# Start of a four-layer kernel: small loads over two queues, context scores as a row bias and one column product, and the first FFN's rows only centred

### What does this kernel compute?

```python
def _L0_xattn_ref(x, adj, W, b):          # x: context (4, 256, 64), adj: layernorm of the rows
    si = jnp.einsum('bnd,d->bn', x, Wi[0])
    sj = jnp.einsum('bnd,d->bn', x, Wj[0])
    xij = jax.nn.sigmoid(si[:, :, None] + sj[:, None, :] + b[0])
    return P_ASEM * xij + (1.0 - P_ASEM) * adj
...
def _L0_ffn_ref(hidden_states, ...):      # hidden_states: layernorm of the new rows
    dense_in = _rms(hidden_states, rn_pre1)
    dense_out = _gelu_tanh(dense_in @ w_gate) * (dense_in @ w_up) @ w_down
    ...
    xr = _rms(x) * router_scale * ROOT
    router_logits = xr @ router_w
    probs = jax.nn.softmax(router_logits, axis=-1)
    top_w, top_i = jax.lax.top_k(probs, K)
    ...
    moe_in = _rms(hidden_states, rn_pre2).reshape(T, h)
    eo = jnp.einsum('tem,emh->teh', _gelu_tanh(g) * u, we_down)     # g, u: moe_in by we_gate, we_up
    moe_out = jnp.einsum('te,teh->th', aff, eo).reshape(b, s, h)
    ...
x = x + jnp.tanh(g_xattn[0]) * _L0_xattn_ref(ctx_512, _layernorm(x, axis=-1), L0_xattn_W, L0_xattn_b)
x = x + jnp.tanh(g_ffn[0]) * _L0_ffn_ref(_layernorm(x, axis=-1), ...)
...                                        # cross attention, self attention, second FFN
```

### What does the change do?

The loads of `ident`, `w_ij` and the five gates go from the queue of SyncE to that of ScalarE, each with its own semaphore. The context's part of the score is computed in plain fp32: two products of 2 columns each give the row terms, which become the bias of the sigmoid, and one product of 256 columns gives the column terms for both tiles, where before eight products on high and low halves gave the sum. The high and low halves of the context are made later, for the cross attention. The rows of the first FFN are centred but no longer multiplied by their factor; it goes into the scale of the Gelu, into the product with the up half, into the router's logits and into the experts' weights. The fillers ahead of the rows go from 36 to 20. The parts of the diff left out are the names of semaphores, the places in the work buffer, and the counts of later waits on `normed`; the second FFN passes the factor 1.

```diff
     sc nm ex rc pn ptr phi pv ohi wo_mm res_ready final_ready""".split()
-BUSY_ROWS, BUSY_PRODUCTS, BUSY_CROSS, BUSY_SELF, BUSY_OTHER, BUSY_MIXTURE, BUSY_ROUTER = 36, 6, (4, 5, 4, 3), 4, 3, 10, 6
+BUSY_ROWS, BUSY_PRODUCTS, BUSY_CROSS, BUSY_SELF, BUSY_OTHER, BUSY_MIXTURE, BUSY_ROUTER = 20, 6, (4, 5, 4, 3), 4, 3, 10, 6
 TABLES = 2 * S + 2 * P + XB + 5 * KT + 2
...
         ctx_rows, wij_col, zeros, sig = cf.take(2 * T, DC), cf.take(2), cf.take(S), cf.take(T, S)
-        cr.at = WORK - 4 * S
-        wi, wj = cr.pair(S), cr.pair(S)
+        ctx_whole, wj_wide, row_bias = cf.take(2 * S), cf.take(P), cf.take(T)
         cf, cr = Cut(work, 0, X_CUT), Cut(work_r, X_CUT, WORK)
...
             sp.dma_start(ctx_rows, a["ctx"].rearrange("(t p) d -> p t d", p=P)).then_inc(s["ctx_loaded"], 16)
-            sp.dma_start(ident[:, :], a["ident"]).then_inc(s["ctx_loaded"], 16)
-            sp.dma_start(wij_col, a["w_ij"]).then_inc(s["ctx_loaded"], 16)
             sp.dma_start(x[:, :, :], a["x"].rearrange("(t p) h -> p t h", p=P)).then_inc(s["x_loaded"], 16)
-            sp.dma_start(on_all[:, 0:5], a["on_all"][0:5].partition_broadcast(P)).then_inc(s["gates_loaded"], 16)
             small = slice(TABLES - 5 * KT - 2, TABLES)
...
                 squares[0] += 1
+            act.dma_start(ident[:, :], a["ident"]).then_inc(s["ident_loaded"], 16)
+            act.dma_start(wij_col, a["w_ij"]).then_inc(s["wij_loaded"], 16)
+            act.dma_start(on_all[:, 0:5], a["on_all"][0:5].partition_broadcast(P)).then_inc(s["gates_loaded"], 16)
             act.wait_ge(s["zeros_ready"], 1)
             act.activation(act_dump[:, :], zeros, ACT.Sigmoid).then_inc(s["warmed"], 1)
             act.wait_ge(s["ctx_tr"], 1)
-            copy(ctxt[0:DC, :], bank(0)[0:DC, :], s["ctx_hi"])
+            copy(ctx_whole[0:DC, :], bank(0)[0:DC, :], s["ctx_whole"])
             act.wait_ge(s["gates_loaded"], 16)
             act.activation(tgate[:, :], gates, ACT.Tanh).then_inc(s["tanh_ready"], 1)
-            act.wait_ge(s["sij"], 1)
-            act.activation(sig, bank(2).rearrange("p (t c) -> p t c", t=T), ACT.Sigmoid, bias=bias0)\
-                .then_inc(s["sig_ready"], 1)
+            act.wait_ge(s["row_bias"], 1)
+            act.wait_ge(s["column_terms"], 1)
+            for t in range(T):
+                act.activation(sig[:, t, :], bank(2, 0, S), ACT.Sigmoid, bias=row_bias[:, t:t + 1]).then_inc(s["sig_ready"], 1)
+            act.wait_ge(s["ctx_whole"], 1)
+            copy(ctxt[0:DC, :], ctx_whole[0:DC, :], s["ctx_hi"])
             act.activation(table_dump[:, 0:1], ident[:, 0:1], ACT.Gelu_apprx_tanh).then_inc(s["warmed"], 1)
...
                 copy(dst, bank(7).rearrange("p (m c) -> p m c", m=2), s["xkv_hi"])
-            def ffn(ph, func, ahead, extra=None):
+            def ffn(ph, func, ahead, row_rstd, extra=None):
                 steps = FFN[ph]
...
                         act.wait_ge(s[ph + "_hid"], HIDDEN[ph][i - 2])
+                    if i == 0:
+                        act.wait_ge(s["rstd_ready"], row_rstd[0])
                     act.activation(silu_out[:, i % 2, 0:ne, :], bank(i % 2, 0, ne * P).rearrange("p (e c) -> p e c", e=ne),
-                                   func).then_inc(s[ph + "_sil"], 1)
+                                   func, scale=row_rstd[1](t)).then_inc(s[ph + "_sil"], 1)
                     split_hi(ahead.get(i), (0,))
...
                      s["xq_act"])
-            ffn("f0", ACT.Gelu_apprx_tanh, F0_SPLITS, rows_of_moe0)
+            ffn("f0", ACT.Gelu_apprx_tanh, F0_SPLITS, (3, lambda t: st[:, 1, t:t + 1]), rows_of_moe0)
             cross_queries(OWN)
...
                 last.then_inc(s["logits"], 1)
-            pe.wait_ge(s["ctx_loaded"], 48)
+            pe.wait_ge(s["ident_loaded"], 16)
+            pe.wait_ge(s["ctx_loaded"], 16)
             for t in range(2 * T):
                 last = pe.transpose(bank(0, t * P, (t + 1) * P)[0:DC, :], ctx_rows[:, t, :], ident[:, :])
             last.then_inc(s["ctx_tr"], 1)
-            pe.wait_ge(s["ctx_lo"], 1)
-            pe.wait_ge(s["wij_lo"], 2)
+            pe.wait_ge(s["ctx_whole"], 1)
+            pe.wait_ge(s["wij_loaded"], 16)
             for t in range(T):
-                o = bank(2, t * S, (t + 1) * S)
-                stacked(o, lambda j: wj[j][:, 0:P], lambda j: ctxt[:, 0:S], stop=False)
-                last = stacked(o, lambda j: ctxt[:, S + t * P:S + (t + 1) * P], lambda j: wi[j], start=False)
-            last.then_inc(s["sij"], 1)
+                last = pe.matmul(bank(3, 2 * t, 2 * t + 2), ctx_whole[0:DC, S + t * P:S + (t + 1) * P], wij_col[0:DC, :],
+                                 start=True, stop=True, skip_group_check=True)
+            last.then_inc(s["row_terms"], 1)
+            pe.wait_ge(s["wj_ready"], 1)
+            pe.matmul(bank(2, 0, S), wj_wide[0:DC, :], ctx_whole[0:DC, 0:S], start=True, stop=True, skip_group_check=True)\
+                .then_inc(s["column_terms"], 1)
             pe.wait_ge(s["ident_ready"], 1)
             keep_busy(BUSY_ROWS, 7)
-            pe.wait_ge(s["normed"], T)
+            pe.wait_ge(s["centred"], T)
             norm_transposes(6, range(T), n)
...
                     wait_split(pe, "xkv")
+                    pe.wait_ge(s["ctx_lo"], 1)
                     pe.wait_ge(s["chosen0"], 1)
...
             dve.memset(zeros, 0.0).then_inc(s["zeros_ready"], 1)
-            dve.wait_ge(s["ctx_loaded"], 48)
+            dve.wait_ge(s["ident_loaded"], 16)
+            dve.tensor_copy(ident16[:, :], ident[:, :]).then_inc(s["ident_ready"], 1)
+            dve.wait_ge(s["wij_loaded"], 16)
             dve.wait_ge(s["zeros_ready"], 1)
-            for i, w in enumerate((wi, wj)):
-                dve.tensor_scalar(w[0], zeros, wij_col[:, i:i + 1], None, ALU.add).then_inc(s["wij_hi"], 1)
-            dve.wait_ge(s["wij_hi"], 2)
-            for i, w in enumerate((wi, wj)):
-                dve.tensor_scalar(w[1], f32(w[0]), wij_col[:, i:i + 1], -1.0, ALU.subtract, ALU.mult)\
-                    .then_inc(s["wij_lo"], 1)
-            dve.wait_ge(s["ctx_hi"], 1)
-            dve.tensor_tensor(ctxt[DC:P, :], bank(0)[0:DC, :], f32(ctxt[0:DC, :]), ALU.subtract).then_inc(s["ctx_lo"], 1)
-            dve.tensor_copy(ident16[:, :], ident[:, :]).then_inc(s["ident_ready"], 1)
+            dve.tensor_scalar(wj_wide, zeros[:, 0:P], wij_col[:, 1:2], None, ALU.add).then_inc(s["wj_ready"], 1)
             dve.wait_ge(s["x_loaded"], 16)
             row_stats()
             ask(st[:, 0, :], mv[:, :, 1], 1.0, EPS_LN)
+            dve.wait_ge(s["gates_loaded"], 16)
+            dve.wait_ge(s["row_terms"], 1)
+            dve.tensor_scalar(row_bias, bank(3, 0, 2 * T).rearrange("p (t w) -> p t w", w=2)[:, :, 0], bias0, None, ALU.add)\
+                .then_inc(s["row_bias"], 1)
             dve.wait_ge(s["tanh_ready"], 1)
...
                     .then_inc(s["xmix"], 1)
-            dve.wait_ge(s["sig_ready"], 1)
+            dve.wait_ge(s["sig_ready"], T)
             dve.wait_ge(s["xmix"], T)
...
                 .then_inc(s["gain_ready"], 1)
+            dve.wait_ge(s["ctx_hi"], 1)
+            dve.tensor_tensor(ctxt[DC:P, :], ctx_whole[0:DC, :], f32(ctxt[0:DC, :]), ALU.subtract).then_inc(s["ctx_lo"], 1)
             await_rstd()
-            normalise(1)
             logits0 = bank(7, 0, T * E0).rearrange("p (t e) -> p t e", t=T)
...
                 step(ins)
-                dve.tensor_tensor(route[0][:, 0:T * E0].rearrange("p (t e) -> p t e", t=T), logits0,
-                                  top8[:, :, 0:1].to_broadcast([P, T, E0]), ALU.subtract).then_inc(s["route_v"], 1)
+                below_top = route[0][:, 0:T * E0].rearrange("p (t e) -> p t e", t=T)
+                step(dve.tensor_tensor(below_top, logits0, top8[:, :, 0:1].to_broadcast([P, T, E0]), ALU.subtract))
+                dve.tensor_tensor(below_top, below_top, per_row(st[:, 1, :], T, E0), ALU.mult).then_inc(s["route_v"], 1)
             def choice0():
...
                 step(dve.reciprocal(st[:, 6, :], st[:, 6, :]))
+                step(dve.tensor_tensor(st[:, 6, :], st[:, 6, :], st[:, 1, :], ALU.mult))
                 step(dve.tensor_tensor(ex0, ex0, pes.rearrange("p (a e) -> p a e", a=1).to_broadcast([P, T, E0]), ALU.mult))
...
                 dve.tensor_scalar(wexp1[:, :], chosen, st[:, 6, 0:1], None, ALU.mult).then_inc(s["aff_ready"], 1)
-            def ffn(ph, ahead, weight, extra=None):
+            def ffn(ph, ahead, weight, row_rstd, extra=None):
                 steps = FFN[ph]
...
                     else:
-                        dve.tensor_tensor(hidden[:, i % 2, 0:ne, :], silu_out[:, i % 2, 0:ne, :],
-                                          bank(i % 2, ne * P, 2 * ne * P).rearrange("p (e c) -> p e c", e=ne), ALU.mult)\
-                            .then_inc(s[ph + "_hid"], 1)
+                        up = bank(i % 2, ne * P, 2 * ne * P).rearrange("p (e c) -> p e c", e=ne)
```

(18 more changed lines are left out.)

### What does the profiler show before the change?

The page is one execution under the profiler, slowest core; times in us unless marked ns, Lnnn a source line. Parts: engine busy times, 40 slices in busy tenths (PEclk is TensorE's granted clock), DMA queues, the critical chain, the costliest instruction groups (busy, mean ns, idle before and its releaser), DMA issues.

```text
span 248.2 us, 3608 instructions; the slowest of 8 cores (246.5 to 248.2 us)
## 1 busy us (share of the span) xinstructions
PE 216.4 (87%) x1172; PEld 164.7 (66%) x1172; DVE 155.4 (63%) x366; ACT 140.9 (57%) x354; POOL 94.9 (38%) x77
## 2 busy tenths in 40 slices
PE   1799897999489898888989899999999879699695
PEld 0563685988385677664567677788766558487584
DVE  1742869966837865567667967454500469969942
ACT  2415884456345789922164787657744679388221
POOL 6110022302303798912226595582760153255200
PEclk9999997999959999999999999999999999799999
DMA  4999945201877111002006924434031899500000
GB/s 94 315 368 334 338 128 170 84 0 38 236 223 215 53 38 52 0 0 84 0 3 213 262 100 128 127 128 129 0 127 36 291 288 315 214 3 0 0 0 24
DMA packets 8994, 32.02 MB, mean 129 GB/s; under 512 B 2320, under 2 KB 2832, under 8 KB 8976
## 3 DMA queue, kind: packets, MB, share of 16 engines
q1 hardware_dynamic: 8976, 31.79, 40.8%
HBM read 31.66 MB, written 0.13 MB: 128 GB/s over the span
## 4 chain that ended last, share of the span: by engine, by line
PE 58%; DVE 18%; ACT 8%; issue 7%; POOL 7%; DMA 1%; SPq 0%; ACTq 0%; DVEq 0%
PE banks L627 22%; PE banks L936 6%; PE banks L947 5%; PE banks L635 5%; DVE w_raw_r L1023 3%; ACT w_hi L414 3%; POOL work L365 2%; PE banks L701 2%; PE banks L914 2%; POOL w_raw_r L342 2%; DVE hidden L1122 2%; PE banks L631 2%; POOL work L381 2%; ACT work_r L403 2%; PE banks L684 1%
## 5 line engine op out<-in xcount | busy, mean ns | idle before, releaser
L342 POOL TENSOR_TENSOR w_raw_r<-w_raw,w_hi 128x512 fp32r<-128x512 f32 (+3 forms) x16 | 28.9, 1806 | 22.5 <-ACT w_hi L414 22.5
L414 ACT ACTIVATE w_hi<-w_raw 128x768 fp32r<-128x768 f32 (+4 forms) x37 | 35.1, 952 | 0.0
L1023 DVE TENSOR_TENSOR w_raw_r<-w_raw,w_hi 128x768 fp32r<-128x768 f32 (+2 forms) x24 | 29.9, 1257 | 2.5 <-ACT w_hi L414 2.5
L469 ACT ACTIVATE silu_out<-banks 128x256 f32<-128x256 f32 (+1 forms) x33 | 12.5, 381 | 27.3 <-PE banks L627 24.9
L335 POOL TENSOR_TENSOR st<-st,neg_half 128x1 f32<-128x1 f32 (+1 forms) x14 | 7.9, 567 | 51.7 <-DVE st L988 51.7
L381 POOL TENSOR_TENSOR work<-work 128x512 f32<-128x512 f32 x9 | 15.4, 1707 | 22.3 <-DVE work L1305 19.5
L403 ACT ACTIVATE work<-banks 128x512 f32<-128x512 f32 x26 | 15.2, 598 | 14.6 <-PE banks L936 7.5
L403 ACT ACTIVATE work_r<-banks 128x512 fp32r<-128x512 f32 (+1 forms) x27 | 15.6, 577 | 11.5 <-PE banks L877 4.6
L1122 DVE SCALAR_TENSOR_TENSOR hidden<-silu_out,wexp,banks 128x128 f32<-128x128 f32 x48 | 14.4, 341 | 10.9 <-ACT silu_out L469 10.9
L701 PE MATMUL banks<-ident,hidden 128*128 128x128 f32 x65 | 13.6, 292 | 8.8 <-DVE hidden L1122 5.8
L627 PE MATMUL banks<-work_r 128*128 128x256 f32 x96 | 19.0, 326 | 0.6 <-DVE work_r L1310 0.6
(11 more groups left out here) (208 smaller groups left out, 578.5 us busy)
## 6 DMA issues: line engine op xcount, KB each, us to landing
w_raw<-in_weights SPq DMA_DIRECT2D x18, 768.0 KB, 7.6
w_raw<-in_weights SPq DMA_DIRECT2D x20, 512.0 KB, 5.2
work<-in_weights SPq DMA_DIRECT2D x6, 768.0 KB, 14.7
w_raw<-in_weights SPq DMA_DIRECT2D x2, 384.0 KB, 13.3
tables<-in_tables SPq DMA_DIRECT2D x1, 576.0 KB, 12.3
on_all<-in_on_all SPq DMA_DIRECT2D x1, 404.0 KB, 8.0
x<-in_x SPq DMA_DIRECT2D x1, 256.0 KB, 4.3
work<-in_ctx SPq DMA_DIRECT2D x1, 128.0 KB, 2.2
```

What stands on the lines that cost most here:

```text
L342: ins = pool.tensor_tensor(part(j, 1)[:, c], raw_chunk(j)[:, c], f32(part(j, 0))[:, c], ALU.subtract)
L414: ins = act.activation(part(j, 0)[:, c], raw_chunk(j)[:, c], ACT.Copy)
L1023: ins = dve.tensor_tensor(part(j, 1)[:, c], raw_chunk(j)[:, c], f32(part(j, 0))[:, c], ALU.subtract)
```

### How fast was the old version?

| what | value |
|---|---|
| time, median of 3 runs (lowest to highest) | 250.29 us (250.26 to 250.32) |
| profiled execution: its own time | 250.38 us |
| its span on the slowest core (core 5) | 248.2 us |
| TensorE matmul busy | 216.4 us (87%) |
| VectorE busy | 155.4 us (63%) |
| ScalarE busy | 140.9 us (57%) |
| chain that ended last, by engine | TensorE 58%, VectorE 18%, ScalarE 8%, GpSimd 7%, issue 7%, DMA 1% |
| filler products L635, whole kernel | 78, 16.0 us busy |
| granted clock of TensorE, 0 to 40 us | 1.00 |
| granted clock, 40 to 60 us and 60 to 80 us | 0.91 and 0.83 |

### What was expected?

The prediction took TensorE's own queue, with 36 fillers ahead of the rows' transposes, to set the time where the change acts. 250.3 - 5.3 (earlier transposes) + 0.4 (router operations) = 245.4 us; it predicted 245.5 us, range 244.0 to 248.0 us.

### Did it help?

Run time went up by 1.4%.

The changed kernel took 254.03 us (median of 5 runs, 253.46 to 254.23) against 250.32 us for the kernel before, measured beside it: 1.0136 times the time, 95% interval 1.0112 to 1.0161. By the medians it is 3.7 us slower, where 4.8 us less was forecast.

What follows compares the result with a forecast made beforehand.

Steps and rivals of the forecast that it cites:

- set the start between them: Ahead of the rows' transposes: TensorE's queue of fillers sets the time; shorter filler and faster rows must come together.
- two new router operations: On the router's logits: two more operations like the 0.17 us one in the chain, about 0.4 us back.
- The weights arrive fast enough in this stretch.: Around the earlier start of the rows: loads of weights would keep up; no size given.
- The rival that was named: First FFN at half pace, or a larger clock dip at 40 to 80 us: 251.5 us; slower by over 0.2%: 0.04.
- the dip of its clock between 40 and 80 us: Second branch of the rival: TensorE's clock dip there grows; either branch costs 6 us or more.
- The named trigger: Fewer fillers and a gap before the rows make TensorE fall back to half pace for the first FFN's products.
- The gain at the rows: Rows' transposes at about 12.0 us against 17.33 us: 5.3 us gained.
- the statistics: VectorE's work on the rows starts near 5.6 us instead of 7.96 us, 2.3 us earlier.
- The fillers start when the column product is issued: TensorE ahead of the rows: fillers begin at about 6 us; 20 last about 5 us, to 11 us.
- The scales inside Gelu and the up product cost nothing: In the first FFN, the rows' factor moved into Gelu and the up product was forecast to add no time.
- The sum itself: Whole kernel: 250.3 - 5.3 + 0.4 = 245.4 us, the gain at the start counted in full.

### Why was the prediction wrong?

**What was right.** The forecast said that TensorE's fillers and VectorE's work on the rows set the start between them and had to shrink together. Both did: the transposes of the rows moved from 16.1 to 17.3 us forward to 12.6 to 14.1 us. The two new router operations stand in the critical chain with 0.17 us each, about the 0.4 us estimated with the waits around them.

**The step that failed: "The weights arrive fast enough in this stretch."** The forecast gave this no number, and it does not hold. On four of the eight profiled cores the weights of the third dense chunk reached ScalarE at 19.6 to 20.8 us, after it had stood ready for them since 17.5 to 18.2 us (and on a fifth at 18.6 us). ScalarE works in order, and the Gelu of the step after stands behind that wait, so TensorE idled 3.6 to 4.7 us instead of 1.3 us. What follows then ran in part at 1.2 GHz, and took 5.4 to 6.9 us where the kernel before takes 4.1 us. On the slowest core, core 2, the granted clock was 0.50 from 25 to 30 us and that stretch took 6.86 us. Its rows went 1.95 us earlier than on the same core before, the second pair of hidden transposes 0.55 us later, the third 3.30 us later. This late load, and the fall of the clock behind it, is the main cause of the measured 3.7 us.

Four runs show it. With the split of that chunk put one step later in ScalarE's and VectorE's programs, and nothing else, the kernel took 248.46 us, 1% less than the kernel before. With the router tables and constants loaded behind that chunk instead of ahead of it, it took 249.18 us. With fillers put into the gap the time came to 251.50 us, so part of the loss is the clock. And the kernel before, with only its filler cut from 36 to 24, took 251.94 us against 250.51 us: the interval of the ratio, 1.0007 to 1.0085, is just clear of no change.

The profile of the kernel before could have told. One of its cores already waited for this chunk, 0.43 us, with its rows transposed at 17.06 us, and an earlier start could only lengthen such a wait. The slowest core, whose rows the forecast read, moved 295 GB/s from 5 to 10 us; another moved 210 GB/s in the same stretch and 214 GB/s in the next. Nor did the shorter queue of SyncE help. The weights of the first two chunks went out 1.4 us earlier, but on the five cores with the late chunk the issue of the router tables behind them took 2.6 to 3.8 us, against 1.5 us on the other three, and ate that head start.

**The rival that was named** was that TensorE falls back to the half pace in the first FFN behind a gap ahead of the rows, or that the dip of its clock between 40 and 80 us grows, for 251.5 us. It was half right: TensorE did fall back to the lower clock in the first FFN, and the time ended above 251.5 us. But on the slowest core there was no gap ahead of the rows: the fillers ended last, and the rows' own wait did nothing; on two others it was 0.65 and 0.78 us. What let the clock fall was the wait for weights behind it. The named trigger does exist: with the split one step later, one core idled 2.11 us ahead of the rows, had 0.66 of the clock from 15 to 20 us and ended last, at 247.3 us against 243.4 to 245.3 us. The page "TensorE: Matmul & The Clock Gate" of the Trainium skill, section "HAM oscillation — how this bites in real kernels", describes a kernel in which the wait for the next slice of weights lets the clock fall, so that the next tile starts at half rate; this case's trace agrees, with 0.50 granted behind a gap of 3.79 us. The later dip grew as well: from 60 to 80 us the granted clock was 0.83 on six cores and 0.91 on two, before 0.83 on two and 0.91 on six.

**Terms that were mis-sized.** The gain at the rows was forecast at 5.3 us, from 17.33 to 12.0 us; it measured about 3.2 us, to 14.12 us on the slowest core. `x` took 4.9 us to land instead of 4.3 us, and the statistics began at 6.29 us, forecast for 5.6 us. The fillers start when the column product is issued, forecast at 6 us, and started at 8.18 us on core 2 (7.1 to 8.6 us on the eight): `w_ij` landed at about 6.1 us, and the product itself took until 8.2 us. All 20 then ran at the slow pace, 6.11 us instead of 5 us, so the fillers and not the rows set the transposes (centred at about 12.9 us, transposed at 14.12 us). The second queue for the small loads did little: on core 2 `w_ij`, issued at 1.21 us instead of 1.76 us, was usable at 6.1 us instead of 5.1 us, and the gates at 8.19 us instead of 8.39 us. The Trainium skill's page "DMA: Bandwidth & Descriptors", section "Issuing engines are not separate DMA queues", says that transfers from several engines interleave on the same 16 DMA engines and only the time to start them is saved; the trace agrees, with 1.21 against 1.76 us at the issue of `w_ij` and nothing gained at its landing.

**"The scales inside Gelu and the up product cost nothing"** missed by little. The Gelu with a factor per row takes 0.47 us instead of 0.38 us, the up product 0.48 us instead of 0.42 us; two such Gelus and one product precede the second pair of hidden transposes, so TensorE's gap there is 1.52 us instead of 1.29 us even without a late load. The Trainium skill's page "ScalarE: Activation LUTs", section "What ACT_TABLE_LOAD costs", puts each pointer operand of a [128,1] column at about 93 ns; the trace agrees, with 0.09 us. These and the 0.34 us of the router operations are far from the loss of 3.7 us.

**The sum itself was too large.** It passed all that is gained at the start on to the end of the kernel. That did not happen even where no chunk was late: on core 3 the third pair of hidden transposes came 4.0 us earlier than on the same core before, and its last instruction 0.9 us earlier, at 246.3 us against 247.2 us; its clock was 0.83 from 60 to 80 us against 0.91 before, and 0.91 from 200 to 220 us against 1.00. And with the tables and constants loaded behind the chunk, so that only one core waited for it, the kernel gained 1.7 us, not 4.8 us.

**What stays open.** Why the clock falls more often later on was not tested. In the changed kernel's profile all eight cores had 0.91 to 0.96 from 200 to 220 us, before two of eight. The last FFN, from its first activation to the end, took 48.3 to 49.6 us there, before 47.1 us on the six cores with a whole clock and 48.5 and 48.7 us on the two others. The slowest core before was one of the two, so this explains little of the 3.7 us, but perhaps why even the kernel with the split one step later gained only 2.5 us. Nor was it tested why DMA is slow on some cores from 5 to 15 us, and on others in another run, or what the move of the small loads to the second queue does to it.

### What carries over to other kernels?

Before moving a start forward, list the loads that the first steps after it need, and read their landing on every core, not on the slowest alone: a filler or a late row may hide that the next load is just in time. Put an in-order engine's wait for a load behind the work that doesn't need it; here the place of one split was worth 5.6 us, about 1 us of it on cores without a wait too. And price an idle stretch of TensorE with what follows it: on the slowest core the late load added 2.3 us to a gap of 1.5 us, and the fall of the clock behind it cost 2.7 us more.

### What did the runs show of the hardware?

- The clock did not fall behind every long gap, and fell behind some rather short ones. Over the 56 core records of the seven profiles, the gap of TensorE ahead of its second pair of hidden transposes was 2.0 us or longer 17 times, and the clock fell in the gap or within about 1.2 us behind it in 11 of these (gaps of 2.01 to 4.72 us; it stayed whole behind one of 3.89 us). In the 39 records with a shorter gap or none it did not fall there.
- DMA of the same loads ran at 206 to 216 GB/s on some cores from 10 to 15 us and at 308 to 336 GB/s on the others of the same run (kernel before: cores 0, 2, 4 and 7 against 1, 3, 5 and 6). In the six profiles with the router tables loaded ahead of the third dense chunk each core moved either 170 to 234 GB/s there or 308 to 384 GB/s, and of the cores 0 and 1, 2 and 3, 4 and 5, 6 and 7 never both were fast.
- Issuing the two small router tables held SyncE's queue for 1.0 to 2.3 us on the eight cores of the kernel before, and for 1.5 to 3.8 us in the changed kernel, where they come 1.4 us earlier; the loads behind them are issued only after that. In the changed kernel it took 1.5 us on the three cores that moved over 330 GB/s from 10 to 15 us, and 2.6 us or more on the other five.
